# Quantised gate and up weights turned tile by tile during the first MLP, and loaded plain at its end

## The chip, the cores and the metric

One Trainium2 chip, all 8 cores. Each core computes one of the 8 sequences (2048 tokens by 1024 features) by itself; the cores don't speak to each other. The metric is the device time in microseconds of the slowest core.

## The reference, cut to what matters

Two layers of a transformer. What bears on the change is the end of layer 0: its first half has an ordinary MLP (1024 to 4096 to 1024, exact GELU), its second a feed-forward block whose inputs and weights are quantised to FP4 values in groups of 16 and back.

```python
# layer 0, attention half, its MLP
h = a + (gelu(a @ W1 + b1) @ W2 + b2)
# layer 0, feed-forward half; H, I = 1024, 2816
def fp4_quant_dequant(x):        # groups of 16 along the last dim
    scale = maximum(max(abs(xb), axis=-1) / 6.0, 1e-12)
    return _GRID[searchsorted(_MID, abs(xb / scale))] * sign(xb / scale) * scale
def fp4_linear(x, w):            # w is (outputs, inputs)
    return einsum('bsk,nk->bsn', fp4_quant_dequant(x), fp4_quant_dequant(w))
h = silu(fp4_linear(x, w_gate)) * fp4_linear(x, w_up)
y = fp4_linear(h, w_down)
```

w_gate and w_up are 2816 x 1024, w_down is 1024 x 2816. The groups of 16 lie along the inputs, while TensorE wants the inputs on the partitions, so quantised weights have to be transposed on their way into the matmuls.

## The kernel before, in words

The program is written engine by engine; every engine runs its list in order, and semaphores tie them together. SBUF is one large f16 tensor, BIG, cut by hand into regions that change their use over time, and some small ones (ROT, XST, QSC, KVN, bct).

**Weights.** There are 68 weight tiles (WQT): 0 to 21 of w_gate, 22 to 43 of w_up, each 128 x 1024, and 24 pieces of w_down, 1024 or 768 wide. Each goes through the same steps: GpSimd's queue loads it in f32 into XST or ROT (weight_tile_in, L1280); VectorE finds the scales and rounds (weight_tiles, L846 to L869), with ScalarE making the magnitudes in between (magnitudes, L645); GpSimd multiplies by the scales (L1291) and stores the f16 result (L1296) in DRAM, in wgoA for gate and up and wgoB for down. Results there still have their outputs as rows. Two tiles are staged at a time, so the load of tile k + 2 starts when tile k is rounded.

**The MLP** goes over four blocks of 512 tokens, tc = 0 to 3. Per block there is an "up" half: 32 chains of 8 matmuls with W1 (L316, called from the MLP loop), each followed by a GELU on ScalarE (L715), and a "down" half: 32 steps of 8 matmuls with W2 (L432), accumulating in all of PSUM. W1 is in SBUF for all of the MLP. W2 is not: SyncE loads its 32 blocks of 128 x 1024 from w2scr in each down half into a ring of eight buffers in WAB (w2_in, L1438); block k2 waits until step k2 - 8 is done. The first eight of the next down half are loaded as the last steps of this one free the buffers. Then VectorE sums the result with the residual (L1106) and takes the statistics. The next up half waits for these sums. WQ_AT gives VectorE 13 weight tiles in each tc from 1 on (29 to 41, 42 to 54, 55 to 67; 19 to 28 in tc 0), and in an up half ScalarE has a tile's magnitudes between its GELUs at k2 = 8, 12, 16, 20, 24, 28 and 31.

**The weights of gate and up come in** during the down half of tc 3, when W1's region is free: from k2 = 9 on, after every second W2 block, SyncE issues chunk(c, up) (L1449), a transposing load of up to 512 outputs x 1024 inputs from wgoA. There are twelve. SyncE's instructions that issue DMAs run in order, so W2 blocks behind a transposing load are issued when that has been issued.

**The feed-forward block** follows: for each of 16 tiles of 128 tokens, gates(tt) makes 12 chains of 8 matmuls (L316) with gate_up(c, up) as the moving operand, and downs(tt) 44 with the transposed w_down, which SyncE loads in two transposing loads (L1472, L1474) after input_tile(1), a transposing move of the second quantised input tile (L1455).

The lines named by rows further: L439 adds the residual as matmuls with the identity, L446 the bias row, L1085 is the last step of quant_input, L1424 turns a tile of 128 x 1024 from SBUF to SBUF, L1479 stores such a tile, L1511 loads half of a layer 1 weight (1 MB).

Of the kernel before, what the change touches and what calls it, by code (L numbers as in the profile page):

```python
# [15 lines left out]
D = 1024  # L16
# [3 lines left out]
FI = 2816  # L20
EPS = 1e-5
FT = D // 128
T = 2048
TT = T // 128
QC = T // 512
# [45 lines left out]
def build_core_program(table, final):  # L71
    nc = bass.Bass("TRN2", target_bir_lowering=False)
    dram = {}
# [21 lines left out]
    def dscr(name, shape):  # L95
        dram[name] = nc.dram_tensor(name, shape, F16, kind="Internal").ap()

    dscr("w2scr", [MLP, D])
    dscr("wgoA", [44 * 128, D])
    dscr("wgoB", [8 * 128, FI])  # L100
    dscr("x2scr", [T, D])
    for w in L1W:
        dscr(w + "_f16", [D, D])

    with contextlib.ExitStack() as ctx:
        def sb(name, shape, dtype):
            return ctx.enter_context(nc.sbuf_tensor(name, shape, dtype))

        def sig(name, step=1):
            return Sig(ctx.enter_context(nc.semaphore(name)), name, table, final, step)  # L110

        BIG = sb("BIG", [128, 90368], F16)
# [17 lines left out]
        QSC = sb("QSC", [128, 3072], F16)  # L130
# [3 lines left out]
        KVN = sb("KVN", [128, 8 * 128], F16)  # L134
# [15 lines left out]
        mm = sig("mm_in_psum")  # L150
# [18 lines left out]
        ft_ld = [sig(f"ffn_chunk_transposed{i}", 16) for i in range(6)]  # L169
# [4 lines left out]
        qw_ld = [sig(f"quant_weights_loaded{i}", 16) for i in range(2)]  # L174
        qw_st = [sig(f"quant_weights_stored{i}", 16) for i in range(2)]
        bc_ld = sig("broadcast_loaded", 16)
        x2_st = sig("x2_stored", 16)
        x2_ld = [sig(f"x2_tile_loaded{i}", 16) for i in range(8)]
        y_st = [sig(f"y_stored{i}", 16) for i in range(2)]

        def blk(buf, b, w, c0=0, c1=None, p0=0, p1=128):
            return buf[p0:p1, b * w + c0:b * w + (w if c1 is None else c1)]

        def rot(sl, c0=0, c1=1024):
            return blk(ROT, sl, 1024, c0, c1)
# [92 lines left out]
        CHUNKS = [(c, 512 if c < 5 else 256) for c in range(6)]  # L278
        THIRDS = [(0, 1024), (1, 1024), (2, 768)]

        def gate_up(c, up):
            base, w = (32768 + c * 8192, 512) if c < 4 else ((0, 512) if c == 4 else (8192, 256))
            return BIG[:, base + up * 8 * w:base + (up + 1) * 8 * w].rearrange("p (f n) -> p f n", n=w)

        def down(k2):
            b = 12288 + k2 * 1024 if k2 < 20 else 65536 + (k2 - 20) * 1024
            return BIG[:, b:b + 1024]

        XQT = [KVN[:, :], BIG[:, 67584:68608]]
        HT = BIG[:, 69632:72448]  # L290
        HALF = XST[:, :].bitcast(F16)
# [4 lines left out]
        def pe_program(h):  # L296
            e = Eng(h)
# [13 lines left out]
            def chain(banks, lhs, rhs, extra=None):  # L311
                last = None
                n = len(lhs)
                for j in range(n):
                    for b, bank in enumerate(banks):
                        last = h.matmul(bank, lhs[j], rhs[j][b], start=(j == 0),  # L316
                                        stop=(j == n - 1 and extra is None))
                if extra is not None:
                    for b, bank in enumerate(banks):
                        last = h.matmul(bank, extra[0], extra[1][b], start=False, stop=True)  # L320
                return last

            for idx, (kind, n) in enumerate(RING):
# [3 lines left out]
                if kind == "p":  # L327
                    w, tt = WHAT[n // 16], n % 16
# [84 lines left out]
            for tc in range(QC):  # L413
                e.wait_ge(ac.at("at", tc))
                for k2 in range(32):
                    n = tc * 32 + k2
# [33 lines left out]
            def gates(tt):  # L450
                e.wait_ge(xq_tr[tt % 2].at("ffn", tt))
                for c, w in CHUNKS:
                    i = tt * 6 + c
                    b = 2 * (i % 2)
                    e.wait_ge(ft_ld[c].at("ffn"))
                    e.wait_ge(ac.at("ffn", "silu", i - 2) if i >= 2 else dv.at("mlp", "sum", 12 + (0, 1, 3)[i]))
                    chain([PS[b][:, 0:w]], [XQT[tt % 2][:, ft * 128:ft * 128 + 128] for ft in range(FT)],
                          [[gate_up(c, 0)[:, ft, :]] for ft in range(FT)]).then_inc(*mm.inc("ffn", "g", i))
                    if i >= 2:
                        e.wait_ge(dv.at("ffn", "h", i - 2))  # L460
                    chain([PS[b + 1][:, 0:w]], [XQT[tt % 2][:, ft * 128:ft * 128 + 128] for ft in range(FT)],
                          [[gate_up(c, 1)[:, ft, :]] for ft in range(FT)]).then_inc(*mm.inc("ffn", "u", i))

            def downs(tt):
                e.wait_ge(hq_tr.at("ffn", tt))
# [2 lines left out]
                chain([PS[4][:, :], PS[5][:, :]], [HT[:, k2 * 128:k2 * 128 + 128] for k2 in range(22)],  # L468
                      [[down(k2)[:, 0:512], down(k2)[:, 512:1024]] for k2 in range(22)]).then_inc(*mm.inc("ffn", "d", tt))
            gates(0)  # L470
            for tt in range(1, TT):
                gates(tt)
# [944 lines left out]
        def sp_program(h):  # L1417
            e = Eng(h)
# [3 lines left out]
            def turned(dst, tt, src, sem, event):  # L1422

                h.dma_start_transpose(out=dst.rearrange("p (f n) -> p f n", n=T)[:, :, tt * 128:tt * 128 + 128], in_=src  # L1424
                                      ).then_inc(*sem.inc(event))
# [7 lines left out]
            def w2_in(tc, k2):  # L1433
                if k2 >= 8:
                    e.wait_ge(mm.at("mlp", "down", tc, k2 - 8))
                elif tc:
                    e.wait_ge(mm.at("mlp", "down", tc - 1, 24 + k2))
                h.dma_start(out=blk(WAB, k2 % 8, 1024), in_=dram["w2scr"][k2 * 128:(k2 + 1) * 128, :]  # L1438
                            ).then_inc(*w2_ld[k2 % 8].inc("mlp", tc, k2))
            for k2 in range(8):  # L1440
                w2_in(0, k2)
            for tt in range(TT):
                e.wait_ge(dv.at("na", "ln", tt))
                turned(G1, tt, blk(G2, tt, D), a_tr[tt // 4], "all")

            def chunk(c, up):
                w = CHUNKS[c][1]
                r0 = up * FI + c * 512
                h.dma_start_transpose(out=gate_up(c, up), in_=dram["wgoA"][r0:r0 + w, :]).then_inc(*ft_ld[c].inc("ffn"))  # L1449

            def input_tile(tt):
                e.wait_ge(dv.at("ffn", "xq", tt))
                if tt >= 2:
                    e.wait_ge(mm.at("ffn", "u", (tt - 2) * 6 + 5))
                h.dma_start_transpose(out=XQT[tt % 2].rearrange("p (f n) -> p f n", n=128), in_=rot(0)  # L1455
                                      ).then_inc(*xq_tr[tt % 2].inc("ffn", tt))
            for tc in range(QC):
                for k2 in range(0 if tc else 8, 32):
                    w2_in(tc, k2)

                    if tc == QC - 1 and k2 >= 8 and k2 % 2:
                        if k2 == 9:
                            e.wait_ge(mm.at("mlp", "up", 127))
                            for k in (42, 43):
                                e.wait_ge(qw_st[k % 2].at(k))
                        chunk((k2 - 9) // 4, (k2 - 9) // 2 % 2)
            input_tile(0)
            e.wait_ge(mm.at("mlp", "down", QC - 1, 34))
# [1 line left out]
            for k in (66, 67):  # L1470
                e.wait_ge(qw_st[k % 2].at(k))
            h.dma_start_transpose(out=BIG[:, 12288:32768].rearrange("p (k n) -> p k n", n=1024),  # L1472
                                  in_=dram["wgoB"][:, 0:2560]).then_inc(*fd_ld.inc())
            h.dma_start_transpose(out=BIG[:, 65536:67584].rearrange("p (k n) -> p k n", n=1024),  # L1474
                                  in_=dram["wgoB"][:, 2560:2816]).then_inc(*fd_ld.inc("ffn"))
# [5 lines left out]
            for tt in range(TT):  # L1481
# [6 lines left out]
                for j, w in THIRDS:  # L1488
                    e.wait_ge(dv.at("ffn", "hq", tt, j))
                    h.dma_start_transpose(out=HT[:, j * 1024:j * 1024 + w].rearrange("p (k n) -> p k n", n=128),  # L1490
                                          in_=HB[tt % 2][j]).then_inc(*hq_tr.inc("ffn", tt))
# [145 lines left out]
```

## Time and profile before

| | us |
|---|---|
| median of 3 runs (2303.59 to 2525.25) | 2313.0 |
| the profiled execution, its own time | 2319.01 |
| its span on the slowest core, core 3 | 2317.4 |
| spans of the eight cores | 2266.0 to 2317.4 |
| granted TensorE clock of the cores | 0.935 to 0.952 |

The profile is of one execution, and of its slowest core. Times in it are microseconds from the start of the span. PE is TensorE, PEld its weight loads, DVE VectorE, ACT ScalarE, POOL GpSimd; SPq is the queue of SyncE, where only the issue of DMAs shows. A row of the table by stage has the stretch and its length, then the busy time of PE, PEld, DVE, ACT and POOL with the number of their instructions, the granted clock, the DMA share and GB/s. A granted clock of 1.00 is 2.4 GHz, 0.50 is 1.2 GHz. The highest of the three times is of a disturbed run.

### The profile page before, as it was taken

How to read it: one execution, taken by the hardware profiler on the slowest of the kernel's cores; microseconds unless marked ns; L12 is line 12 of the kernel's file. 1: busy time of each engine (PE TensorE's matmuls, PEld its weight loads, DVE VectorE, ACT ScalarE, POOL GpSimd, SP SyncE). 2: the span in 40 equal slices, each digit the busy share in tenths (PEclk: the TensorE clock that was granted, in tenths of full speed). 3: DMA queues.
4: the chain of work that ended last, by engine and by line, in shares of the span. 5: the costliest groups of instructions: out<-in, count | busy, mean ns of one | idle time of the engine just before them, and what ended most of it. 6: DMA issues, size and time to landing. Idle time of an engine off the chain costs nothing.

```text
span 2317.4 us, 30112 instructions; the slowest of 8 cores (2266.0 to 2317.4 us)
## 1 busy us (share of the span) xinstructions
PE 2025.9 (87%) x10108; PEld 846.3 (37%) x10108; DVE 1534.9 (66%) x2386; ACT 811.5 (35%) x1115; POOL 428.2 (18%) x599
## 2 busy tenths in 40 slices
PE   5798798699799898566999999989999998878997
PEld 2233244344344444222444444433333332223443
DVE  3578877376887878627788888852655533254775
ACT  1453333471323324100122112211356776663332
POOL 5122233013232323200000000000322111111001
PEclk9898899899999999888999999998889998888999
DMA  9986348649254453989343333355000101222012
GB/s 151 167 146 100 74 109 186 124 82 259 87 159 141 128 169 93 219 145 158 62 78 73 77 71 67 76 122 134 1 1 1 37 1 28 64 60 69 1 64 82
DMA packets 279383, 224.03 MB, mean 97 GB/s; under 512 B 224448, under 2 KB 228800, under 8 KB 276800
## 3 DMA queue, kind: packets, MB, share of 16 engines
q1 hardware_dynamic: 245856, 113.02, 22.7%
q0 software_dynamic: 33376, 109.09, 21.7%
q8 instruction: 84, 1.38, 0.2%
q14 instruction: 67, 0.55, 0.1%
HBM read 189.04 MB, written 52.95 MB: 104 GB/s over the span
## 4 chain that ended last, share of the span: by engine, by line
PE 52%; DVE 24%; SPq 7%; issue 7%; DMA 6%; ACT 3%; DVEq 1%; POOL 1%; ACTq 0%; POOLq 0%
PE ps L316 25%; PE ps L305 11%; PE ps L432 5%; SPq L1449 4%; PE ps L510 3%; PE ps L529 3%; DMA BIG<-BIG 3%; DVE BST L881 3%; PE ps L536 2%; DVE QSC L869 2%; DVE QG L846 2%; SPq L1472 2%; DVE QG L849 1%; DVE QSC L1079 1%; DVE QG L1071 1%
## 5 line engine op out<-in xcount | busy, mean ns | idle before, releaser
L316 PE MATMUL ps<-BIG 128*128 128x512 f16 (+1 forms) x4544 | 1029.7, 387 | 152.1 <-DMA BIG<-Wq 26.7
L316 PEld LDWEIGHTS ps<-BIG 128*128 128x128 f16 x4544 | 445.6, 100 | 716.4 <-issue 250.3
L758 ACT ACTIVATE BIG<-ps 128x1024 f16<-128x1024 f32 (+1 forms) x320 | 269.7, 894 | 168.5 <-PE ps L510 168.2
L432 PE MATMUL ps<-BIG 128*128 128x512 f16 x1024 | 236.5, 392 | 50.6 <-DMA BIG<-w2scr 45.5
L305 PE MATMUL ps<-BIG 128*128 128x512 f16 x1024 | 279.3, 415 | 1.3 <-DVE BIG L1150 1.2
L316 PE MATMUL ps<-BIG,KVN 128*128 128x512 f16 (+1 forms) x768 | 161.4, 370 | 22.2 <-DVE bct L1128 21.1
L432 PEld LDWEIGHTS ps<-BIG 128*128 128x128 f16 x1024 | 100.8, 100 | 184.6 <-issue 77.1
L1407 POOL TENSOR_TENSOR BIG<-BIG,consts_b_s 128x256 f16<-128x256 f16 x128 | 88.3, 703 | 357.6 <-ACT BIG L758 356.2
L305 PEld LDWEIGHTS ps<-BIG 128*128 128x128 f16 x1024 | 92.0, 103 | 155.8 <-issue 119.1
L715 ACT ACTIVATE BIG<-ps,consts_f_s 128x512 f16<-128x512 f32 x128 | 86.4, 684 | 114.5 <-PE ps L316 113.8
L510 PE MATMUL ps<-BIG 64*128 64x512 f16 (+3 forms) x640 | 97.2, 369 | 30.4 <-ACT BIG L758 28.7
L1291 POOL TENSOR_TENSOR bct<-QSC,QG 128x1024 f16<-128x1024 f16 (+1 forms) x57 | 112.9, 1981 | 54.8 <-DVE QSC L869 54.1
L316 PEld LDWEIGHTS ps<-BIG,KVN 128*128 128x128 f16 x768 | 75.4, 100 | 108.7 <-issue 37.1
L529 PE MATMUL ps<-BIG 128*64 128x512 f16 (+3 forms) x640 | 95.3, 378 | 8.8 <-POOL BIG L1407 3.2
L881 DVE BATCH_NORM_STATS2 BST<-ps 128x6 f32<-128x512 f32 x96 | 62.2, 690 | 53.4 <-PE ps L320 49.1
L536 PE MATMUL ps<-BIG 128*64 128x512 f16 (+3 forms) x640 | 90.8, 365 | 0.0
L645 ACT ACTIVATE QSC<-XST 128x512 bf16<-128x512 f32 (+1 forms) x70 | 42.1, 617 | 137.8 <-DVE XST L857 137.5
L1176 DVE BATCH_NORM_STATS2 BST<-ps 128x6 f32<-128x512 f32 x32 | 22.2, 694 | 102.5 <-PE ps L308 102.5
L645 ACT ACTIVATE QSC<-ROT 128x512 bf16<-128x512 f32 (+1 forms) x66 | 39.1, 615 | 114.0 <-DVE ROT L857 113.7
L849 DVE SCALAR_TENSOR_TENSOR QG<-QG 128x64 f32<-128x64 f32 (+1 forms) x68 | 70.4, 1035 | 7.1
L738 ACT ACTIVATE bct<-ps 128x512 f16<-128x512 f32 x32 | 19.1, 597 | 155.3 <-PE ps L316 155.2
L738 ACT ACTIVATE XST<-ps 128x512 f16<-128x512 f32 x32 | 19.1, 597 | 147.6 <-PE ps L316 147.5
(201 smaller groups left out, 2272.4 us busy)
## 6 DMA issues: line engine op xcount, KB each, us to landing
BIG<-w2scr SPq DMA_DIRECT2D x128, 256.0 KB, 4.4
wgoA<-bct POOLq DMA_DIRECT2D x33, 256.0 KB, 3.0
w2scr<-W POOLq DMA_DIRECT2D x32, 256.0 KB, 5.8
BIG<-W POOLq DMA_DIRECT2D x8, 1024.0 KB, 33.9
XST<-w_gate POOLq DMA_DIRECT2D x12, 512.0 KB, 10.0
XST<-w_up POOLq DMA_DIRECT2D x11, 512.0 KB, 5.0
ROT<-w_up POOLq DMA_DIRECT2D x11, 512.0 KB, 4.8
ROT<-w_gate POOLq DMA_DIRECT2D x10, 512.0 KB, 7.8
```

The source lines that it names most:

```text
L305: last = h.matmul(bank, lhs[j], rhs[j], start=(first and j == 0), stop=(final and extra is None and j == len(lhs) - 1))
L316: last = h.matmul(bank, lhs[j], rhs[j][b], start=(j == 0), stop=(j == n - 1 and extra is None))
L432: last = h.matmul(DB[j][half], blk(G3, k2, 512, j * 128, j * 128 + 128), blk(WAB, k2 % 8, 1024, half * 512, half * 512 + 512), start=(k2 = ...
L510: last = h.matmul(PSW[n % 2][:, hd * 512 + q0:hd * 512 + 512], blk(KS, t, T, kt * 128, kt * 128 + 128, hd * 64, hd * 64 + 64), blk(QS[qc % ...
L529: h.matmul(PSW[2][hd * 64:hd * 64 + 64, q0:512], VS[:, t * T + kt * 128 + hd * 64:t * T + kt * 128 + hd * 64 + 64], prob(n)[:, hd, q0:512] ...
L536: last = h.matmul(PSW[2][hd * 64:hd * 64 + 64, 512 + q0:1024], ONES64, prob(n)[:, hd, q0:512], start=(kt == 0), stop=(kt == 4 * qc + 3))
L758: h.activation(prob(n)[:, :, q0:512], PSW[n % 2][:, :].rearrange("p (h c) -> p h c", c=512)[:, :, q0:512], AF.Exp).then_inc(*ac.inc("attn" ...
L849: h.scalar_tensor_tensor(QG[:, 0:ng], QG[:, 0:ng], 6e-12, QG[:, 0:ng], op0=ALU.max, op1=ALU.max).then_inc(*dv.inc())
L881: h.bn_stats(BST[:, b + 6 * i:b + 6 * i + 6], src[:, i * 512:i * 512 + 512]).then_inc(*dv.inc())
L1291: h.tensor_tensor(result_of(k)[:, 0:w].rearrange("p (g c) -> p g c", c=16), QSC[:, 2048:2048 + w].rearrange("p (g c) -> p g c", c=16), QG[ ...
L1407: h.tensor_tensor(p, p, cs["trimask"][:, :].unsqueeze(1).broadcast_to([128, 2, 128]), op=ALU.mult).then_inc(*pl.inc("attn", "mask", n))
L1449: h.dma_start_transpose(out=gate_up(c, up), in_=dram["wgoA"][r0:r0 + w, :]).then_inc(*ft_ld[c].inc("ffn"))
```

## The change

A third DRAM tensor, wgoT, holds the gate and up tiles transposed. During tc 1 to 3 of the MLP SyncE takes the 44 results one by one: a transposing load of tile k from wgoA into one of two small buffers (TURN: the middle third of QSC, and KVN), then a store of it to wgoT. Tiles 0 to 9 are turned in a row at the start of the up half of tc 1 (after w2_in(1, 7)), 10 to 14 one at a time after W2 blocks 11, 15, 19, 23 and 27 of its down half; 15 to 24 and 25 to 29 likewise in tc 2; 30 to 43 in a row in the up half of tc 3. Each turn waits until its buffer's last content is stored and until the result is in wgoA; the store of tile k - 1 follows the issue of turn k. In the down half of tc 3 the twelve chunk loads stay at their places but are plain. Since a tile now is a block [128 inputs, 8 groups of inputs x 128 outputs], gate_up holds up to four tiles of 1024 columns, and the moving operand of a gate matmul becomes up to four blocks of 128 columns, 1024 apart.

```diff
+    dscr("wgoT", [44 * 128, D])
...
+        wt_tr = [sig(f"weight_tile_turned{i}", 16) for i in range(2)]
+        wt_st = [sig(f"weight_tile_kept{i}", 16) for i in range(2)]
...
-            return BIG[:, base + up * 8 * w:base + (up + 1) * 8 * w].rearrange("p (f n) -> p f n", n=w)
+            return BIG[:, base + up * 8 * w:base + (up + 1) * 8 * w].rearrange("p (t n) -> p t n", n=D)
...
+        TURN = [QSC[:, 1024:2048], KVN[:, :]]
...
-                          [[gate_up(c, 0)[:, ft, :]] for ft in range(FT)]).then_inc(*mm.inc("ffn", "g", i))
+                          [[gate_up(c, 0)[:, :, ft * 128:ft * 128 + 128]] for ft in range(FT)]).then_inc(*mm.inc("ffn", "g", i))
...
-                          [[gate_up(c, 1)[:, ft, :]] for ft in range(FT)]).then_inc(*mm.inc("ffn", "u", i))
+                          [[gate_up(c, 1)[:, :, ft * 128:ft * 128 + 128]] for ft in range(FT)]).then_inc(*mm.inc("ffn", "u", i))
...
+            def tile_turned(k):
+
+                if k >= 2:
+                    e.wait_ge(wt_st[k % 2].at(k - 2))
+                e.wait_ge(qw_st[k % 2].at(k))
+                h.dma_start_transpose(out=TURN[k % 2].rearrange("p (f n) -> p f n", n=128),
+                                      in_=dram["wgoA"][k * 128:k * 128 + 128, :]).then_inc(*wt_tr[k % 2].inc(k))
+
+            def tile_kept(k):
+                e.wait_ge(wt_tr[k % 2].at(k))
+                h.dma_start(out=dram["wgoT"][k * 128:k * 128 + 128, :], in_=TURN[k % 2]).then_inc(*wt_st[k % 2].inc(k))
+
+            def tiles_turned(k0, k1):
+                for k in range(k0, k1):
+                    tile_turned(k)
+                    if k:
+                        tile_kept(k - 1)
+
             def chunk(c, up):
-                w = CHUNKS[c][1]
-                r0 = up * FI + c * 512
-                h.dma_start_transpose(out=gate_up(c, up), in_=dram["wgoA"][r0:r0 + w, :]).then_inc(*ft_ld[c].inc("ffn"))
+                n = CHUNKS[c][1] // 128
+                r0 = (up * 22 + c * 4) * 128
+                h.dma_start(out=gate_up(c, up), in_=dram["wgoT"][r0:r0 + n * 128, :].rearrange("(t p) n -> p t n", p=128)
+                            ).then_inc(*ft_ld[c].inc("ffn"))
...
+            TURNED = {1: (0, 10, 15), 2: (15, 25, 30), 3: (30, 44, 44)}
             for tc in range(QC):
                 for k2 in range(0 if tc else 8, 32):
                     w2_in(tc, k2)
-
-                    if tc == QC - 1 and k2 >= 8 and k2 % 2:
-                        if k2 == 9:
+                    if tc and k2 == 7:
+                        if tc == 1:
+                            e.wait_ge(mm.at("num", TT - 1))
+                        tiles_turned(*TURNED[tc][:2])
+                        if tc == QC - 1:
+                            tile_kept(43)
                             e.wait_ge(mm.at("mlp", "up", 127))
                             for k in (42, 43):
-                                e.wait_ge(qw_st[k % 2].at(k))
+                                e.wait_ge(wt_st[k % 2].at(k))
+                    if tc in (1, 2) and k2 % 4 == 3 and 8 < k2 < 28:
+                        k = TURNED[tc][1] + k2 // 4 - 2
+                        tiles_turned(k, k + 1)
+                    if tc == QC - 1 and k2 >= 8 and k2 % 2:
                         chunk((k2 - 9) // 4, (k2 - 9) // 2 % 2)
```

## Rows read from the trace of the kernel before

**Rows 1.** The page: the span, and DMA share in 40 slices
```profile
span 2317.4 us, 30112 instructions; the slowest of 8 cores (2266.0 to 2317.4 us)
...
DMA  9986348649254453989343333355000101222012
```

**Rows 2.** Table by stage: up half, down half of tc 2, then of tc 3
```profile
722.00:792.00 70.00, 61.10 (x269) 26.43 (x269) 57.40 (x81) 30.82 (x47) 18.15 (x18) 0.95 0.22 70
792.00:849.00 57.00, 57.00 (x288) 26.44 (x285) 47.76 (x63) 8.20 (x14) 21.22 (x22) 1.00 0.78 234
849.00:915.80 66.80, 59.65 (x257) 25.41 (x257) 53.53 (x80) 30.53 (x47) 15.27 (x17) 0.95 0.20 61
915.80:1029.20 113.40, 71.61 (x296) 29.19 (x296) 49.22 (x71) 7.95 (x14) 21.47 (x21) 0.85 1.09 202
```

**Rows 3.** Waits, 915.8 to 1029.2: total us, times, longest
```profile
DVE BIG L1106 <- PE ps L446: 51.5, 1, 51.5
PE ps L432 <- DMA BIG<-w2scr: 41.8, 11, 7.5
```

**Rows 4.** SyncE's queue in the down half of tc 3: start, us
```profile
921.78 11.84 SPq L1449 DMA_TRANSPOSE BIG<-wgoA  x1
...
1020.75 3.57 SPq L1449 DMA_TRANSPOSE BIG<-wgoA  x1
```

**Rows 5.** VectorE's timeline in the up half of tc 2: one tile to the next
```profile
745.97 1.22 DVE L846 TENSOR_REDUCE QG<-ROT 128x64 f32<-128x1024 f32 x1
...
754.14 1.22 DVE L846 TENSOR_REDUCE QG<-XST 128x64 f32<-128x1024 f32 x1
```

**Rows 6.** VectorE's timeline at the ends of the down halves, tc 1 and 2
```profile
721.06 4.87 DVE L1106 SCALAR_TENSOR_TENSOR BIG<-BIG,ps 128x512 f16<-128x512 f16 x8 [2.38 <-PE ps L446]
...
848.00 4.87 DVE L1106 SCALAR_TENSOR_TENSOR BIG<-BIG,ps 128x512 f16<-128x512 f16 x8 [4.06 <-PE ps L446]
```

**Rows 7.** VectorE's timeline at the end of the down half of tc 3
```profile
975.50 1.23 DVE L1085 TENSOR_TENSOR ROT<-QSC,QG 128x1024 f16<-128x1024 f16 x1
1028.17 4.87 DVE L1106 SCALAR_TENSOR_TENSOR BIG<-BIG,ps 128x512 f16<-128x512 f16 x8 [51.45 <-PE ps L446]
```

**Rows 8.** Table by stage: stretches with busy DMA engines and no transposes
```profile
541.00:561.00 20.00, 16.07 (x70) 6.17 (x69) 5.92 (x10) 1.23 (x2) 6.15 (x6) 1.00 1.03 265
561.00:581.00 20.00, 19.91 (x93) 8.77 (x91) 18.09 (x24) 2.94 (x5) 6.15 (x6) 1.00 0.96 293
```

**Rows 9.** L1511 at 1829.5: issue ns, then landing, two loads of 1 MB
```profile
L1511 SPq DMA_DIRECT2D BIG<-out_W_f x2: 382/444/506, 1829.5 to 1829.9; - x2
...
DMA to landing us min/median/max: 5.3/6.6/7.8
```

**Rows 10.** Landing of weight tile loads (L1280), 590 to 917, 917 to 980; who waited
```profile
DMA to landing us min/median/max: 3.3/4.0/6.1
...
  DVE QG L846: 7.0, 3
...
DMA to landing us min/median/max: 6.3/8.7/11.2
```

**Rows 11.** L1472, the transposing load of w_down: issue ns, landing
```profile
L1472 SPq DMA_TRANSPOSE BIG<-wgoB x1: 36384/36384/36384, 1047.3 to 1047.3; - x1
...
DMA to landing us min/median/max: 39.3/39.3/39.3
```

**Rows 12.** Single transposes (L1424: issue ns, landing), then landing of stores (L1479)
```profile
L1424 SPq DMA_TRANSPOSE BIG<-BIG x80: 1217/1294/16847, 40.4 to 2140.7; - x80
...
DMA to landing us min/median/max: 3.0/3.6/26.6
...
DMA to landing us min/median/max: 2.0/2.4/4.4
```

**Rows 13.** TensorE's timeline: groups of 512-column and of 128-column matmuls
```profile
791.82 1.95 PE L439 MATMUL ps<-consts_b_s,BIG 128*128 128x128 f16 x32
793.60 6.64 PE L432 MATMUL ps<-BIG 128*128 128x512 f16 x30
```

## The prediction

> **What bounds the kernel now.** I read the page first: TensorE is busy 87% of the span, so only stretches in which it is not busy, or runs at the lower clock, can give time back. The strip of 40 slices puts the change at slices 10 to 19: DMA share stands at 9 in slice 17 [rows 1]. Then the stages. The MLP has four passes (tc 0 to 3), each an "up" half (32 groups of 8 matmuls) and a "down" half (32 steps of 8 matmuls that consume one W2 block each). The table by stage shows the down half of tc 2 at 57.0 us with TensorE busy all of it, and that of tc 3, with the same work plus the twelve transposing loads, at 113.4 us, TensorE busy 71.6, clock 0.85, DMA share 1.09 [rows 2]. So 113.4 - 57.0 = 56.4 us are lost there. The waits of that stretch name the cause: TensorE waited 41.8 us in 11 waits for W2 blocks, and VectorE 51.5 us for the end of the down half [rows 3]. The queue of SyncE shows why: between one pair of W2 blocks and the next it sits 3.6 to 11.8 us in one transposing load, twelve times from 921.8 to 1024.3 us; the rows shown are the first and the last of the twelve [rows 4]. 44 tiles of 262 KB in 102.5 us.
>
> The up halves are bounded otherwise. TensorE waits there for PSUM that ScalarE frees; ScalarE has put the next weight tile's magnitudes between its GELUs and waits for VectorE. The VectorE timeline shows a quantised tile every 8.17 us (the tensor_reduce of L846 at 745.97, then 754.14) without a gap [rows 5]. From k2 = 8 on an up half goes at VectorE's pace, and what makes VectorE late there is paid in full. At the end of the down halves of tc 1 and 2 VectorE has 2.4 and 4.1 us to spare [rows 6].
>
> **Removed: twelve transposes in the last down half.** Without them this half could take 57.0 us, so it would end at 915.8 + 57.0 = 972.8 and not at 1029.2. Two things stand in the way. VectorE ends its own list (seven weight tiles and quant_input(0)) at 975.50 + 1.23 = 976.7 and sums only then; it now sums at 1028.2 [rows 7]. That caps the gain at 51.5 us. The second is the DMA engines, since the same bytes still come in. From 917.7 on they carry W2 blocks 8 to 31 (24 x 0.262 = 6.3 MB), the gate and up weights (44 x 0.262 = 11.5 MB) and VectorE's tiles (4.7 MB of loads and stores, from the five loads that are left [rows 10] and the eight results), 22.5 MB. What rate do plain transfers get? Down half of tc 2: 234 GB/s at share 0.78, which is 300 at full share [rows 2]; the stretches 541 to 561 and 561 to 581: 265 and 293 GB/s at a full DMA [rows 8]. Two 1 MB loads that had the engines to themselves landed 5.3 and 7.8 us after issues 0.4 us apart, which is 1.05 MB in 2.9 us, 360 GB/s [rows 9]. I take 300 GB/s, as the mix is that of the down halves, with ends 265 and 360. 22.5 MB / 300 = 75 us, so the queue is empty at 992.7; the last W2 block is 0.5 MB ahead of the end, 991, and the last two steps and the bias row need 3.6 + 1.9 us more, less what overlaps: the half ends at about 995. Gain 1029 - 995 = 34 us; by 265 GB/s it is 24, by 360 it is 45. TensorE's eight blocks loaded ahead only shift the wait, the engines being behind from about the 20th us on. SyncE needs about 0.5 us to issue a plain load of 1 MB [rows 9], nothing beside 3.6 to 11.8. After this half everything hangs on its end as before: the 36.4 us transposing load of w_down starts after input_tile(1), which follows the sums [rows 9, 11].
>
> The Trainium skill ("Advanced Engine Details and Errata", section X-Bar Transpose (TRN2)) says that transposing DMAs on TRN2 are as fast as regular ones, 350 to 400 GB/s expected. That speaks against this change. The rows say: 20 tiles of w_down, 5.24 MB, in 39.3 us to landing, 133 GB/s [rows 11], against 360 for the plain pair. The measured numbers disagree with the rule here; by it the loads would take as long as before, and the rival "bytes" below is what it would give.
>
> **Added: 44 single transposes, 44 stores, in tc 1 to 3.** Ten (tiles 0 to 9) from the start of tc 1's up half, five singly in its down half, the same again in tc 2, fourteen in tc 3's up half. Each tile is in wgoA long before: 43, the last, is VectorE's second of tc 2 and is turned in tc 3. Cost of one: a single transpose issues in 1.2 us and lands after 3.0 (least) to 3.6 us (median of 80, with a source in SBUF, the nearest rows), a store lands after 2.4 [rows 12]. Two buffers alternate, so one tile takes an estimated (3.6 + 2.4 + about 1.5 for issues and waits) / 2 = 3.8 us: 38 us for ten, 53 us for fourteen. What is queued behind on SyncE? The waits wt_tr and wt_st hold back only w2_in(tc, 8), which needs the down half's first step anyway; with blocks 0 to 7 loaded ahead, ready 8 x 1.8 = 14 us later. In tc 3 that is from 847.5 to 930, 82 us for 53 us of work: hidden. If a tile took over 5.9 us it would no longer be. In the down halves a tile adds 1.2 to 3 us to SyncE between W2 issues, against 14 us of blocks loaded ahead: hidden too.
>
> Not hidden is the DMA time. A tile is 1.8 us of saturated engines for the turn (36.4 us / 20 [rows 11]) and 0.9 for the store. Share in an up half: 0.20 to 0.22 now [rows 2], plus 10 x 2.7 / 70 = 0.39, or 14 x 2.7 / 66.8 = 0.57, so 0.6 to 0.8. In a down half: 0.78 plus 5 x 2.7 / 57 = 0.24, so 1.0. This hits VectorE's weight tiles. 33 of their loads between 590 and 917 us landed after 3.3 / 4.0 / 6.1 us (min, median, max) and VectorE never waited for one; the five under the transposes landed after 6.3 / 8.7 / 11.2, and it waited 7.0 us in 3 waits, 1.4 per load [rows 10]. The slack is 8.17 - 0.5 for issue = 7.7 us. How often will a load meet the transposes? In the up halves 3, 3 and 4 loads fall in the bursts of 38, 38 and 53 us: 10 loads at half that price, 7 us. In the two down halves 14 loads, at a quarter of it, 5 us, of which 2.4 + 4.1 us of VectorE's slack hide most: 1 us. Loss 8 us. Its ends: 0 (all land inside 7.7 us) and 24 x 1.4 = 34 less the 6.5, about 27. The last down half has no transposes any more, so VectorE's 7.0 us of waits there may go, which counts only where VectorE is the bound.
>
> **Matmuls that read the weights in blocks.** gate_up now gives the moving operand as four blocks of 128 columns, 2 KB apart, 1536 times. No row of before has such an operand. The nearest: 32 matmuls of 128 columns start 1.78 us ahead of the next group (791.82 to 793.60), 56 ns each, so four are 222 ns; the matmuls of 512 columns go at 6.64 us / 30 = 221 [rows 13]. Even broken into four they would cost 1 to 3 ns more, by the rounding of these rows, 5 us in all. I take 0, bounds 0 and 5; a gain is excluded since no column is saved. The Trainium skill ("SBUF — State Buffer", section Door 1: The DMA port swizzle) says that only leaving a 16-byte line costs; no run here shows it.
>
> **The sum.** -34 + 8 + 0 = -26 us. The profiled execution took 2319.0 us by the clock outside, span 2317.4 [rows 1], 6.0 above the median of 2313.0. 2319 - 26 = 2293 on its scale, 2287 against the median. A measurement of this kernel tells about 2% (46 us) from no change: 2267 and 2359 are the limits.
>
> **Rivals.**
> - Forecast: the last down half becomes bound by plain transfers. 2287; with the ends (24 to 45 of gain, up to about 15 of loss) 2268 to 2304. Chance 0.60.
> - VectorE is the bound: DMA engines reach 335 GB/s and more, and the half ends when VectorE is through, at 976.7. For it speaks the pair at 360; against it that in the down halves all engines' mixes stayed at 265 to 300. -51.5 + 3 = -48: 2265. Chance 0.15.
> - Bytes: transposing was not what made it slow, the engines were full (share 1.09) and all cores load at once; plain loads then get the 202 GB/s of that stretch [rows 2]. 22.5 MB / 202 = 111 us, end at 1029, no gain, loss 8: 2321. Against it 293 GB/s at share 0.96 [rows 8]. Chance 0.10.
> - Slower: VectorE's weight tile loads fall behind the turns all through tc 1 to 3. Each late load cost 7.0 / 3 = 2.3 us; 33 of them less 6.5 is 70, less the gain of 34, +36: 2349. It decides from 40.5 / 33 = 1.2 us lateness per load, that is, from landings at 7.7 + 1.2 = 8.9 us, about the 8.7 of the rows under transposes. Against it: the share of 0.6 to 0.8, not 1.09. Chance 0.10.
> - The turning isn't hidden: a turn blocks as in the worst row, 16.8 us [rows 12], and fourteen tiles take over 82 us. At 8 us a tile w2_in(3, 8) comes 14 x 8 - 82 = 30 us late, which eats the gain: 2287 + 30 = 2317. Chance 0.05.
>
> **How the numbers follow.** The likeliest gives 2287. The range 2262 to 2322 takes in forecast, VectorE and bytes, and leaves out the slower one and the tails. Faster by over 2% is the VectorE rival (it straddles 2267) and the forecast's edge: 0.17. Slower by over 2% (2359) is only the upper end of the slower rival: 0.07. Within: 0.76.
>
> **What the profile of after would show.** The down half of tc 3 near 78 us (down from 113), TensorE waiting for W2 some 20 us, DMA share near 1 and 290 to 300 GB/s in it; the twelve loads at about 0.5 us on SyncE's queue. The up halves of tc 1 to 3 a few us longer, VectorE's L846 with new waits for DMA of w_up, w_gate or w_down summing to some 10 us; turning bursts of 38 and 53 us. L316 in the gates unchanged near 13.1 us per 68 matmuls. Most likely to make it wrong: the rate of plain loads beside W2, and the lateness of the weight tiles.

## The result and the profile after

| | before | after |
|---|---|---|
| median of the runs, us | 2308.9 (4 runs) | 2289.6 (4 runs, 2282.3 to 2498.1) |
| ratio to before | | 0.9881 (95%: 0.9839 to 0.9922) |
| the profiled execution, us | 2319.0 | 2282.3 |
| its span, slowest core | 2317.4 (core 3) | 2280.7 (core 6) |

The change makes the kernel 1.2% faster, some 27 us, by the interval 18 to 37. A later comparison of the same two kernels gave 0.9877 (e8_again below). Some runs, here the highest on either side, are disturbed, and as the medians include them (here they lie 19 us apart) and the ratios don't, versions are compared by their ratios. Forecast were 2287 us and a gain of 26.

How the execution of after splits, first by the page: span, queue volumes and DMA share in 40 slices. It answers to [rows 1].

```profile
span 2280.7 us, 30331 instructions; the slowest of 8 cores (2248.6 to 2280.7 us)
...
DMA  9975257838749586879443344337000101222012
...
q1 hardware_dynamic: 259040, 136.10, 25.4%
```

SyncE's queue moves 23 MB more than before (113.0 MB there): 44 tiles turned and stored. Of slices 11 to 16 (counted from 1), which are the passes tc 1 to 3 up to the last down half, five of six are fuller: 39 tenths together, 23 before.

The table by stage of core 6 answers to [rows 2]: the up half of tc 2, that of tc 3, then the last down half in four pieces and as a whole. Columns as before.

```profile
736.00:803.00 67.00, 58.58 (x256) 25.16 (x254) 55.23 (x79) 30.76 (x47) 16.38 (x17) 0.95 0.52 142
862.00:927.00 65.00, 58.02 (x257) 25.08 (x256) 53.40 (x80) 30.53 (x47) 15.13 (x16) 0.97 0.64 154
927.00:947.00 20.00, 15.76 (x96) 7.99 (x96) 17.22 (x24) 3.45 (x6) 8.28 (x9) 0.98 0.88 187
947.00:970.00 23.00, 13.88 (x44) 5.23 (x45) 17.46 (x25) 2.28 (x4) 8.19 (x8) 0.72 0.93 273
970.00:1003.00 33.00, 26.72 (x100) 10.40 (x99) 14.33 (x22) 2.22 (x4) 5.15 (x5) 0.84 1.01 347
1003.00:1017.00 14.00, 12.94 (x58) 5.22 (x56) 1.27 (x3) 0.00 (x0) 0.00 (x0) 1.00 0.76 217
927.00:1017.00 90.00, 69.29 (x296) 28.84 (x296) 50.29 (x72) 7.95 (x14) 21.63 (x22) 0.87 0.92 272
```

The reader is to see two things. In the up halves the DMA share rose from 0.22 and 0.20 to 0.52 and 0.64, and yet they are no longer than before. And the last down half is not evenly fed: for its first 20 us the engines carry only 187 GB/s, at a share of 0.88, and only from 970 on 347.

The waits of that stretch, in total, times and longest, answer to [rows 3]; and SyncE's queue from the last turns on answers to [rows 4].

```profile
DVE BIG L1110 <- PE ps L450: 29.1, 1, 29.1
PE ps L436 <- DMA BIG<-w2scr: 20.4, 9, 8.5
```

```profile
929.04 1.24 SPq L1455 DMA_TRANSPOSE QSC<-wgoA  x1
930.37 0.74 SPq L1460 DMA_DIRECT2D wgoT<-KVN  x1
937.82 1.24 SPq L1455 DMA_TRANSPOSE KVN<-wgoA  x1
939.15 0.53 SPq L1460 DMA_DIRECT2D wgoT<-QSC  x1
942.54 0.32 SPq L1460 DMA_DIRECT2D wgoT<-KVN  x1
947.34 0.80 SPq L1442 DMA_DIRECT2D BIG<-w2scr  x2
948.18 0.43 SPq L1471 DMA_DIRECT2D BIG<-wgoT  x1
```

TensorE's wait for W2 fell from 41.8 to 20.4 us. A plain chunk load takes SyncE 0.4 to 4.2 us (median of twelve 0.6), where transposing ones took 3.6 to 11.8. But W2 block 8, the first of the x2 at 947.34, is issued 20 us after the down half began at 927.2. SyncE was still turning tiles 42 and 43, and then it waited 4.2 us for the store of tile 43 to land. The diff has that wait ahead of block 8, though only the loads of wgoT need it; no run moves it. TensorE's timeline shows what that did: eight steps from blocks loaded ahead, then 8.47 us of nothing.

```profile
927.17 1.89 PE L436 MATMUL ps<-BIG 128*128 128x512 f16 x8 [1.14 <-ACT BIG L719]
928.89 1.95 PE L443 MATMUL ps<-consts_b_s,BIG 128*128 128x128 f16 x32
930.68 12.25 PE L436 MATMUL ps<-BIG 128*128 128x512 f16 x56
951.40 6.02 PE L436 MATMUL ps<-BIG 128*128 128x512 f16 x16 [8.47 <-DMA BIG<-w2scr]
```

One core of one execution is a thin basis, as the spans of the eight differ by 30 to 50 us. So I took the borders of the halves from TensorE's timeline on all eight cores (a down half from its first L432 matmul to its last of the bias row; this definition gives 59.0 where the window of the prediction gave 57.0) and averaged. Each row is one execution; e7_wdown_plain differs from after only behind the MLP, so three rows show the MLP of after. "Block 8" is how long after the first step of the last down half W2 block 8 is issued.

| mean of 8 cores, us | up 1 | down 1 | up 2 | down 2 | up 3 | last down (range) | MLP* | block 8 |
|---|---|---|---|---|---|---|---|---|
| before | 80.3 | 59.0 | 68.2 | 59.0 | 66.3 | 109.0 (104 to 115) | 441.8 | 3.7 |
| after | 80.7 | 59.8 | 68.4 | 59.3 | 65.8 | 85.2 (80 to 90) | 419.3 | 11.9 |
| e8_again (the same) | 80.6 | 59.9 | 67.7 | 59.5 | 65.8 | 82.5 (80 to 87) | 415.9 | 8.9 |
| e7_wdown_plain (the same MLP) | 80.3 | 60.2 | 68.5 | 60.0 | 66.1 | 83.5 (80 to 88) | 418.6 | 9.5 |
| e1_balanced | 80.7 | 60.2 | 68.0 | 61.0 | 65.0 | 78.2 (77 to 81) | 413.1 | 3.8 |
| e2_turns_only | 80.0 | 60.0 | 68.5 | 59.0 | 65.4 | 111.8 (102 to 121) | 444.8 | 11.2 |
| e3_plain_only | 79.9 | 59.0 | 67.7 | 59.0 | 66.3 | 80.8 (79 to 83) | 412.8 | 3.8 |
| e4_late_chunks | 80.8 | 59.7 | 67.9 | 61.0 | 65.0 | 73.0 (67 to 78) | 407.4 | 3.8 |
| e5_spread | 80.7 | 59.6 | 68.3 | 59.1 | 65.6 | 63.3 (61 to 66) | 396.6 | 3.7 |
| e6_burst12 | 80.4 | 59.7 | 67.6 | 59.1 | 65.5 | 80.0 (76 to 83) | 412.3 | 3.8 |
| e9_burst22 | 80.7 | 59.6 | 67.8 | 98.7 | 65.8 | 78.4 (76 to 81) | 451.2 | 3.8 |

*From the end of the first down half, tc 0, to that of the last.

The MLP became 22.5 us shorter, 23.8 of it in the last down half, and everything else there moved by 1.3 us together. What follows is nearly the same in both executions, on the mean of the cores: from the end of the MLP to the first turned hidden tile 54.4 and 53.3 us, then 461.7 and 459.0 for the other 15, and the tail 181.2 on every core of both. One place differs for a reason that isn't the change: layer 1's attention took 548 us on nearly all cores of both, but 569 and 571 on cores 2 and 3 of the profile of before, which had a granted clock of 0.93 between 1600 and 1900 us where the others had 0.99. Core 3 was the slowest. So the difference of the two spans, 36.7 us, is no measure of the change, and the ratio is.

### The profile page after: what moved, and what is told of

The parts are those of the page before. It is cut to its first block, busy times and chain, and to the rows that moved or that the text cites. A ratio compares the mean times of both kernels' runs of the same rounds, so it can differ in the third digit from the quotient of the medians.

```text
span 2280.7 us, 30331 instructions; the slowest of 8 cores (2248.6 to 2280.7 us)
## 1 busy us (share of the span) xinstructions
PE 1996.2 (88%) x10108; PEld 840.0 (37%) x10108; DVE 1529.8 (67%) x2386; ACT 811.3 (36%) x1115; POOL 429.5 (19%) x599
## 4 chain that ended last, share of the span: by engine, by line
PE 51%; DVE 21%; DMA 11%; SPq 7%; issue 6%; ACT 3%; DVEq 1%; POOL 1%; ACTq 0%; POOLq 0%
PE ps L320 26%; PE ps L309 10%; PE ps L436 3%; PE ps L514 3%; PE ps L533 3%; DMA BIG<-BIG 3%; DVE BST L885 3%; PE ps L540 2%; DMA wgoT<-KVN 2%; DMA wgoT<-QSC 2%; SPq L1442 2%; SPq L1503 2%; DVE QSC L873 2%; DVE QG L850 2%; DMA ROT<-w_up 1%
## 5 line engine op out<-in xcount | busy, mean ns | idle before, releaser
L436 PE MATMUL ps<-BIG 128*128 128x512 f16 x1024 | 234.6, 389 | 32.2 <-DMA BIG<-w2scr 27.3
L309 PE MATMUL ps<-BIG 128*128 128x512 f16 x1024 | 260.8, 393 | 2.1 <-DVE BIG L1154 2.0
L1295 POOL TENSOR_TENSOR bct<-QSC,QG 128x1024 f16<-128x1024 f16 (+1 forms) x57 | 113.0, 1982 | 53.8 <-DVE QSC L873 53.1
```

The source lines that it names most:

```text
L309: last = h.matmul(bank, lhs[j], rhs[j], start=(first and j == 0), stop=(final and extra is None and j == len(lhs) - 1))
L436: last = h.matmul(DB[j][half], blk(G3, k2, 512, j * 128, j * 128 + 128), blk(WAB, k2 % 8, 1024, half * 512, half * 512 + 512), start=(k2 = ...
L1295: h.tensor_tensor(result_of(k)[:, 0:w].rearrange("p (g c) -> p g c", c=16), QSC[:, 2048:2048 + w].rearrange("p (g c) -> p g c", c=16), QG[ ...
```

## The experiments

**e1_balanced.** The burst in tc 3 cut to six tiles.

```diff
-            TURNED = {1: (0, 10, 15), 2: (15, 25, 30), 3: (30, 44, 44)}
+            TURNED = {1: (0, 14, 19), 2: (19, 33, 38), 3: (38, 44, 44)}
```

> All 44 tiles are still turned, but 14 in a row in the up halves of tc 1 and tc 2 and only 6 in that of tc 3. Theory (the burst of 14 in tc 3 at 5.8 us a tile keeps SyncE from issuing W2 block 8 until 20 us after the down half has begun): block 8 is issued within 1 us of the first step, the down half of tc 3 falls from 85 us (mean of the cores) to about 70, ratio to before about 0.982. Rival (only the bytes of the plain loads matter, the burst is covered by the eight blocks loaded ahead): the down half stays near 85 us, ratio 0.988. If turning costs VectorE its weight tiles in time, the up halves of tc 1 and 2 grow by some us.

Measured: 2286.6 us, ratio 0.9883 (0.9847 to 0.9919). Block 8 is issued 3.8 us after the first step, which is when step 0 is done. So "within 1 us" was mis-stated, but the delay is gone. The last down half is 78.2 us, 7 less than in after; I had expected 15. The MLP is 6.2 us shorter, which the ratio can't show. The direction speaks for the burst, the size says that it is the smaller part of what is left. There is a bonus: two cores have a down half of tc 2 of 64.5 and 67.4 us, and exactly on these block 8 of tc 2 was late, 9.1 and 8.2 us after the start, 3.7 or 3.8 on the others. That looks like the same effect, moved by fourteen tiles in tc 2. It isn't the only one there: with block 8 on time, core 5 of e4_late_chunks took 63.5 us for this half and core 1 of e7_wdown_plain 64.9, both at a DMA share of 0.99, and TensorE waited there for a later W2 block. Five single turns beside the W2 blocks and the weight tiles already nearly fill the engines.

**e2_turns_only.** The turns stay, the loads are as before.

```diff
-                h.dma_start(out=gate_up(c, up), in_=dram["wgoT"][r0:r0 + n * 128, :]...
+                h.dma_start_transpose(out=gate_up(c, up), in_=dram["wgoA"][r0:r0 + w, :])...
-                          [[gate_up(c, 0)[:, :, ft * 128:ft * 128 + 128]] for ft in range(FT)]
+                          [[gate_up(c, 0)[:, ft, :]] for ft in range(FT)]
```

> The 44 tiles are turned and stored as in the changed kernel, but nothing reads them: the twelve loads stay transposing ones from wgoA. The price of the added part alone. Theory (turning is hidden in tc 1 and 2, and late only at the end of tc 3): up halves within 1 us of before, the last down half about 107 + 5 to 10 us, total 5 to 10 us over before, ratio 1.003. Rival (my prediction: late weight tiles cost 8 us in the up and down halves of tc 1 to 3): those halves together 8 us longer.

Measured: 2317.4 us, ratio 1.0014 (0.9988 to 1.0040). Up and down halves of tc 1 and 2 and the up half of tc 3 together 332.9 us against 332.8 before, so my 8 us of late weight tiles are not there. The last down half took 111.8 against 109.0. The price of everything added is 3 us in the MLP. Block 8 of the last down half came 11.2 us after the start, late as in after, and yet the half grew by no more than 2.8 us.

**e3_plain_only.** No turns; the loads are plain, from wgoA, so the gate and up products are of unturned weights.

```diff
-                    if tc and k2 == 7:
-                        ...tiles_turned(*TURNED[tc][:2])...
-                in_=dram["wgoT"][r0:r0 + n * 128, :]
+                in_=dram["wgoA"][r0:r0 + n * 128, :]
```

> No tile is turned; the twelve plain loads take the unturned results from wgoA, the same bytes in the same shape, so the gate and up products are of wrong weights. The gain of the removed part alone. Theory (without the burst the plain loads are bound by the DMA engines at about 340 GB/s, 22.5 MB): last down half about 68 to 72 us, ratio 0.982. Rival by my prediction's 300 GB/s: 78 us, ratio 0.986. Rival bytes at 202 GB/s: 107 us, ratio 1.0.

Measured: 2282.9 us, ratio 0.9876 (0.9832 to 0.9920). The last down half takes 80.8 us on the mean, 79 to 83: my prediction's 78, not the 70 that one good stretch of core 6 had led me to expect, and not the 107 of the "bytes" rival. The table by stage of core 0, where the half began at 932:

```profile
932.00:942.00 10.00, 9.87 (x70) 5.53 (x71) 9.03 (x12) 0.99 (x2) 5.18 (x5) 1.00 0.63 141
942.00:1002.00 60.00, 42.57 (x180) 17.73 (x178) 39.01 (x58) 6.96 (x12) 16.40 (x16) 0.94 0.99 316
```

The reader is to see DMA share 0.99 at 316 GB/s for 60 us: the stage is now bound by plain transfers. The same bytes in the same place, transposed, took 109.0 us without turns (before); with the turns it is 111.8 us transposed (e2) and 85.2 plain (after). So plain loads are worth 28 us in the one pair and 27 in the other. How much of that is the slower transfer, and how much SyncE's queue standing in the transposing loads, the runs don't separate. The Trainium skill's rule ("Advanced Engine Details and Errata", X-Bar Transpose (TRN2)) that transposing is as fast as regular transfer is not borne out by these pairs.

**e4_late_chunks.** Balanced as e1, and six of the twelve loads moved behind input_tile(0).

```diff
-                    if tc == QC - 1 and k2 >= 8 and k2 % 2:
+                    if tc == QC - 1 and 8 <= k2 < 20 and k2 % 2:
                         chunk((k2 - 9) // 4, (k2 - 9) // 2 % 2)
             input_tile(0)
+            for i in range(6, 12):
+                chunk(i // 2, i % 2)
```

> As e1_balanced, and of the twelve plain loads the last six (chunks 3 to 5) are issued after W2 block 31 and input_tile(0). Theory (in the last down half TensorE is bound by the DMA engines, since W2 blocks stand behind weights that are needed later): 17 MB ahead of the last W2 block instead of 22, so the half comes down to 59 to 62 us, where VectorE is then nearly the bound; gates(0) waits at most a few us for chunk 3. Ratio about 0.978. Rival (the bytes are only moved to where they are waited for again): what the half gains, the gates or the w_down load lose, ratio as e1_balanced.

Measured: 2282.1 us, ratio 0.9854 (0.9806 to 0.9902). The last down half fell to 73.0, not to 59 to 62. TensorE's timeline of core 0 (its half began at 932.4) shows that the waits lie together and then end:

```profile
968.84 5.27 PE L436 MATMUL ps<-BIG 128*128 128x512 f16 x16 [5.46 <-DMA BIG<-w2scr]
...
984.49 23.24 PE L436 MATMUL ps<-BIG 128*128 128x512 f16 x96 [4.32 <-DMA BIG<-w2scr]
```

The ratio missed its 0.978 too. The six loads still stood one between every two W2 blocks up to block 19, so the queue was overfull there, TensorE waited, and the last twelve steps ran without a wait. So the sum of the bytes doesn't decide alone, and e5 spaces the loads.

**e5_spread.** Bursts of 12, 11 and 11; one plain load after every fourth W2 block; the other six behind input_tile(0) as in e4.

```diff
-            TURNED = {1: (0, 10, 15), 2: (15, 25, 30), 3: (30, 44, 44)}
+            TURNED = {1: (0, 12, 17), 2: (17, 28, 33), 3: (33, 44, 44)}
...
-                    if tc == QC - 1 and k2 >= 8 and k2 % 2:
-                        chunk((k2 - 9) // 4, (k2 - 9) // 2 % 2)
+                    if tc == QC - 1 and k2 >= 8 and k2 % 4 == 1:
+                        chunk((k2 - 9) // 8, (k2 - 9) // 4 % 2)
```

> Bursts of 12, 11 and 11 tiles in the three up halves, five single turns in each of the down halves of tc 1 and 2, six plain loads of gate and up spread over the last down half (after W2 blocks 9, 13, 17, 21, 25, 29), and the other six after input_tile(0). Theory (the last down half is bound by what the queue carries ahead of each W2 block, and by a late W2 block 8 where a burst is too long): every down half of tc 1 and 2 at 59 to 60 us, the last one 61 to 65 (73.0 in e4_late_chunks, where six loads stood between the first twelve blocks), MLP from the end of the first down half to that of the last 399 to 402 us against 419.3 in the changed kernel, ratio 0.979. Rival (the total amount of bytes in the half decides, not their order): about 73 us again.

Measured: 2274.2 us, ratio 0.9829 (0.9804 to 0.9854). The last down half is 63.3 us (61 to 66), in the forecast 61 to 65, and the MLP 396.6, somewhat under the forecast 399 to 402. It is the fastest version, 45 us of MLP below before and 22.7 below after. The ratio is less than this promises (0.979 expected, 0.983 measured); after the MLP 3 us come back on the mean until the first hidden tile is turned (57.5; 54.4 in before). e3, which moves no load, has 57.5 there too, so the moved loads needn't be the reason. The table by stage of its slowest core, core 2, with the whole half, and then two of the waits in it:

```profile
939.00:1005.00 66.00, 60.97 (x296) 27.52 (x294) 49.69 (x72) 7.96 (x14) 21.14 (x21) 0.97 0.89 272
```

```profile
DVE QG L850 <- DMA ROT<-w_down: 6.6, 3, 3.2
PE ps L436 <- DMA BIG<-w2scr: 4.9, 3, 2.1
```

TensorE is busy 61 of 66 us at clock 0.97; its wait for W2 blocks is 4.9 us where after had 20.4. VectorE's waits for its tiles are 7.1 us in all (the row and 0.5 for XST), 4.9 in after.

**e6_burst12.** Only the bursts of e5, nothing else.

> Only the split of the bursts differs from the changed kernel: 12, 11 and 11 in place of 10, 10 and 14. Theory (a burst costs when it outlasts the time that the eight W2 blocks loaded ahead cover, 80 us, and at 4.5 to 5.8 us a tile fourteen do and eleven or twelve don't): no down half of tc 2 above 61 us (e1_balanced has two at 64.5 and 67.4), the last one near 80 as in e3_plain_only. Rival (the five us between the changed kernel and e1_balanced are the share of DMA time that the turns take from the start of the down half, in proportion to their number): last down half at 82 to 83, between 78 (6 tiles) and 85 (14).

Measured: 2290.1 us, ratio 0.9885 (0.9845 to 0.9926). The last down half is 80.0, block 8 comes after 3.8 us, and no down half of tc 2 is over 59.5. With 11 tiles it is e3's 80.8 with none: the rival's 82 to 83, a cost in proportion to the number of tiles, doesn't show. The distance is small beside the 76 to 83 of the single cores; e9 below is the sharper test. The ratios of after, e1 and e6 can't be told apart, as their MLPs differ by 7 us at most; the stages carry this verdict.

**e7_wdown_plain.** After, and the two transposing loads of w_down replaced by plain ones of as many bytes, so that the down product is of wrong weights.

```diff
-            h.dma_start_transpose(out=BIG[:, 12288:32768].rearrange("p (k n) -> p k n", n=1024),
-                                  in_=dram["wgoB"][:, 0:2560]).then_inc(*fd_ld.inc())
+            h.dma_start(out=BIG[:, 12288:32768].rearrange("p (k n) -> p k n", n=1024),
+                        in_=dram["wgoT"][0:2560, :].rearrange("(k p) n -> p k n", p=128)).then_inc(*fd_ld.inc())
...
```

> The changed kernel, with the two transposing loads of w_down replaced by plain loads of the same bytes from wgoT, so that the last product is of wrong weights. The disputed price by itself: 5.24 MB transposed land after 39.3 us (133 GB/s). Theory (plain loads run at 300 to 350 GB/s): the 5.24 MB land after 16 to 19 us and the first hidden tile is turned some 20 us earlier, so the time from the end of the last down half to the first of the hidden tiles' transposes falls from 53 to about 33 us; ratio 0.980. Rival (a transposing load is as fast as a plain one when nothing else is on the engines): it lands after 36 us or more and nothing moves.

Measured: 2287.1 us, ratio 0.9858 (0.9822 to 0.9894). Its issue and landing on core 4, to be held against [rows 11]:

```profile
L1503 SPq DMA_DIRECT2D BIG<-wgoT x1: 470/470/470, 1028.1 to 1028.1; - x1
...
DMA to landing us min/median/max: 23.8/23.8/23.8
```

220 GB/s against 133, and an issue of 0.5 us instead of 36.4. The landing was forecast at 16 to 19 us; 23.8 is a miss, and the 300 GB/s were not reached. The first hidden tile is turned 27.1 us after the MLP, 53.3 in after: 26 us won, more than the 20 expected. But the other 15 tiles then take 479.9 us where they took 459.0, so 21 of the 26 are given back. In after TensorE runs gates while w_down comes in (busy 42.4 of the 56 us from 1017 to 1073 on core 6), so the wait is mostly covered: a large gain of one transfer, worth 5 us in this execution. The ratio, forecast at 0.980, can't be told from that of after.

**e8_again.** The changed kernel, unaltered.

> The changed kernel once more, unaltered, in the same job as its before, for a narrower interval. By the stage tables (MLP 22.5 us shorter) the ratio should be 0.990; by the first comparison 0.988. Over 0.992 would contradict the stage tables.

Measured: 2284.0 us (12 runs), ratio 0.9877 (0.9842 to 0.9912). Stages as above, with block 8 8.9 us late on the mean and a last down half of 82.5, between after and e6: how late depends on the execution.

**e9_burst22.** The same mechanism made large.

```diff
-            TURNED = {1: (0, 10, 15), 2: (15, 25, 30), 3: (30, 44, 44)}
+            TURNED = {1: (0, 10, 15), 2: (15, 37, 42), 3: (42, 44, 44)}
```

> The changed kernel with 22 tiles in a row in the up half of tc 2 and only 2 in that of tc 3 (10 and 22 and 2 in a row, 5 and 5 singly). Theory (a burst that outlasts its cover keeps W2 block 8 back, at 5.1 us a tile): the burst takes 112 us, W2 block 8 of tc 2 is issued some 44 us after the first step of the down half where it is 4 us otherwise, and TensorE, which has blocks for 14 us, makes that down half 59 + 34 = 93 us; the last down half is 80 as in e3_plain_only. Ratio about 1.002. Rival (SyncE's order doesn't matter, the five us that the burst of 14 cost in tc 3 were DMA time): down half of tc 2 below 65 us, ratio 0.988.

Measured: 2317.7 us, ratio 1.0008 (0.9964 to 1.0051). The down half of tc 2 takes 98.7 us on the mean (95 to 102), forecast 93, rival under 65. SyncE's queue and TensorE's timeline of core 2, where the half began at 801:

```profile
846.05 0.52 SPq L1460 DMA_DIRECT2D wgoT<-KVN  x1
846.67 1.82 SPq L1442 DMA_DIRECT2D BIG<-w2scr  x4
```

```profile
804.78 11.60 PE L436 MATMUL ps<-BIG 128*128 128x512 f16 x53
851.34 44.36 PE L436 MATMUL ps<-BIG 128*128 128x512 f16 x192 [34.96 <-DMA BIG<-w2scr]
```

Block 8 comes 46 us after the start and TensorE stands still for 35 us (the first row starts at the edge of the view, 805). The whole gain of the plain loads is eaten. The last down half, with two tiles ahead of it, is 78.4.

## Why the prediction was right, and where it wasn't

The time was forecast at 2287 and measured at 2290, and the form of the gain was the one named: the last down half bound by plain transfers. But that the sum -34 + 8 + 0 came out is in part luck: the gain was taken 6 us too large, the late weight tiles 7 us too large, and some 3 to 5 us for the burst of fourteen, taken as hidden, were left out. These errors nearly cancel.

**The term of -34 us, the plain transfers.** Right in kind. The rate taken, 300 GB/s, was measured at 316 for a full stretch in e3. The half without turns took 80.8, forecast 78. The term was too large all the same, for the reason that it was counted from core 3, whose half took 113.5 us, while the mean of the cores was 109.0: 109.0 - 80.8 = 28. The rivals "VectorE is the bound" (no core of e3 under 79) and "bytes" (28 us between before and e3, 27 between e2 and after, at equal bytes) are both rejected.

**"82 us for 53 us of work: hidden".** This step failed. It is the cost of a turned tile that was mis-sized: 3.8 us by [rows 12], whose transposes have their source in SBUF. From one turn's issue to the next it was 5.0, 5.4 and 5.4 us in the three bursts of after on the mean of the cores (4.8 to 5.1 in e8), 5.9 on the slowest core. The rows of after, landing of turns and of stores while fourteen were made, show what it is made of:

```profile
DMA to landing us min/median/max: 3.3/4.5/8.4
...
DMA to landing us min/median/max: 2.8/3.8/7.3
```

(4.5 + 3.8 + 1.5) / 2 is 4.9, and the slow ones, up to 8.4 and 7.3, can account for the rest. Fourteen tiles at 5.4 are 76 us, and the up half of tc 3 with its start leaves 67 before step 0. I had rightly named 5.9 us as the limit, but treated it as sharp: blocks loaded ahead keep TensorE going for 14 us, but no W2 block and none of the plain loads is on its way meanwhile (187 GB/s in the first 20 us on core 6), and in a half bound by the engines that is time lost too. Price by after against e6 and e3: 85.2 - 80.0 or 80.8, about 5 us; 2.5 in e8 and 3.5 in e7. The single cores of these three executions agree: where block 8 came up to 7 us after step 0 (6 cores) the last down half took 80 to 83 us, where it came 12 us or more after (10 cores) 84 to 90. That alone could come from cores with slower transfers throughout; but e6 took the lateness away and e9 made it large, and there TensorE stood still for 35 us.

**The term of +8 us, late weight tiles.** The waits came about as forecast in sum but not in place. VectorE waited for loads of weight tiles 6.5 us in 6 waits up to 927 us. The landings, to be held against [rows 10], are first those from 590 to 927 us and then those of the up half of tc 3:

```profile
DMA to landing us min/median/max: 3.5/5.3/9.8
...
DMA to landing us min/median/max: 3.5/5.3/7.5
```

In the three up halves VectorE waited for none of them. Five of the six waits, 5.5 us, fell in the down halves of tc 1 and 2, where W2's transfers and single turns meet, and there these halves grew by 0.8 and 0.3 us on the mean of the cores, so most was hidden; the sixth, 1.0 us, came at the start of the last one. The step that failed is "10 loads at half that price": up to share 0.64 a load lands inside the 7.7 us. Measured: 1.3 us in after and 0.1 in e2, in all of tc 1 to 3 but the last half. With landings at 5.3 us in place of 8.9, and a turn every 5.4 us in place of 8, the two slower rivals are out as well.

**The term of 0 for the moving operand in blocks.** Right. 100 matmuls of the steady feed-forward block, of which the first 56 are of the gates and read blocks in after, before and then after:

```profile
1215.23 20.34 PE L316 MATMUL ps<-BIG 128*128 128x512 f16 x100 [2.01 <-DVE XST L1128]
```

```profile
1202.88 20.34 PE L320 MATMUL ps<-BIG 128*128 128x512 f16 x100 [2.01 <-DVE XST L1132]
```

The 40 matmuls with four blocks took 8.93 us from the first start to the next group's in both.

**Together.** Plain transfers -28, burst +5 (2.5 to 5), turning otherwise +1, which is -22.5 in the MLP of the profile of after; the ratio says -27 with 18 to 37. What the 5 us between are, or whether they are there, the runs don't settle: e8 has -26 in the MLP, and what comes after it varies by some us from one execution to the next. The spans averaged over all eight cores depend less on which core happens to be the slowest: over the runs that the ratios take, e8 is 28 us below its before (about 23 to 33), e3 some 28 and e5 43 below theirs, e2 6 above.

## What to carry to other kernels

A transposition by DMA that is paid where everything waits can be prepaid tile by tile in stages whose DMA engines are mostly free: 34 of the 44 turns fell in up halves with a share of about 0.2, all 44 cost 1 us outside the last half (and the burst 2.5 to 5 in it) and saved 28. The work put ahead of a queue must end before the first transfer behind it is due, with the round trips (two landings a tile through two buffers) counted at their loaded values; split it evenly over the stages that have room. And once a stage is bound by transfers, look at what stands ahead of what in the queue: weights needed 20 us later don't belong between the blocks that TensorE waits for, and moving and spacing six loads was worth 16 us of the MLP (e6 to e5), of which 12 were left when the first hidden tile was turned.

## What the runs showed of the hardware

- With plain loads of 1 MB from DRAM on all eight cores at once, beside W2 blocks and weight tiles, the engines of a core carried 316 GB/s for 60 us at DMA share 0.99 (e3), and 347 for 33 us (after); with the same bytes transposed the share was 1.09 at 202 GB/s [rows 2]. So a full share isn't a rate: with the transposing loads the engines were as busy for two thirds of the bytes per us.
- A weight tile's load beside turns landed after 5.3 us (median) in the up half of tc 3, at DMA share 0.64, and also over all of tc 1 to 3, against 4.0 before the change [rows 10]; beside single turns and W2 blocks, in the down halves of tc 1 and 2, after 7.8 and 6.9.
- A moving operand of four blocks of 128 columns, 2 KB apart, costs TensorE nothing measurable (8.93 us for 40 such matmuls and for 40 with 512 columns in a row).
- On two cores of one execution the granted clock was 0.93 for 300 us of the same work at which six others had 0.99 or 1.00, and these two took 21 us longer. It changes which core is the slowest, and is larger than most single terms of this prediction.
